# Value products of a masked attention layer from fp16 halves, with the softmax's division moved behind them

**Profiler page.** The page is one execution under the profiler, slowest core; times in us unless marked ns, Lnnn a source line. Parts: engine busy times, 40 slices in busy tenths (PEclk is TensorE's granted clock), DMA queues, the critical chain, the costliest instruction groups (busy, mean ns, idle before and its releaser), DMA issues.

```text
span 4140.6 us, 79278 instructions
## 1 busy us (share of the span) xinstructions
PE 4068.8 (98%) x30720; PEld 2491.1 (60%) x30720; DVE 3046.9 (74%) x5662; ACT 2620.6 (63%) x4874; POOL 894.2 (22%) x1285
## 2 busy tenths in 40 slices
PE   5999999999999999999999999999999999999998
PEld 3665666656666565665656666566665666656664
DVE  6767777777777777777777777777767777677777
ACT  4766666666666666666666666666666656666664
POOL 3004022040221303213031130311204022040221
PEclk9999999999999999999999999999999999999999
DMA  3001010010100101000010000101001010010100
GB/s 140 1 1 52 11 39 24 1 62 1 44 19 6 57 1 44 19 29 34 1 47 16 34 29 1 49 14 34 29 1 49 14 39 24 1 62 1 40 13 21
DMA packets 56722, 114.92 MB, mean 28 GB/s; under 512 B 4768, under 2 KB 4768, under 8 KB 56352
## 3 DMA queue, kind: packets, MB, share of 16 engines
q1 hardware_dynamic: 56352, 109.86, 7.6%
HBM read 76.28 MB, written 33.55 MB: 27 GB/s over the span
## 4 chain that ended last, share of the span: by engine, by line
PE 94%; DVE 2%; ACT 2%; issue 1%; DMA 0%; POOL 0%; SPq 0%; DVEq 0%; POOLq 0%; ACTq 0%
PE ps_f L395 30%; PE ps_t L365 23%; PE ps_o L378 22%; PE ps_s L351 17%; ACT probs L730 1%; PE ps_t L435 1%; ACT pt L718 1%; DVE ps_s L506 1%; DVE probs L498 0%; DVE ht_lo L518 0%; PE ps_s L395 0%; ACT q_hi L708 0%; DVE q_lo L537 0%; DMA w_stage<-in_L_gnn_w_qkv 0%; DVE w_stage L684 0%
## 5 line engine op out<-in xcount | busy, mean ns | idle before, releaser
L718 ACT ACTIVATE pt<-ps_t 128x512 f32<-128x512 f32 x2048 | 1105.6, 593 | 996.0 <-PE ps_t L365 996.0
L506 DVE CUSTOM_DVE_ANT_0 ps_s<-ps_s,mask,score_scale 128x1024 f32<-128x1024 f32 x1024 | 1278.2, 1290 | 376.1 <-PE ps_s L351 370.0
L730 ACT ACTIVATE probs<-ps_s,neg_max 128x1024 f32<-128x1024 f32 x1024 | 1143.5, 1117 | 334.9 <-PE ps_t L365 320.7
L365 PE MATMUL ps_t<-ident,probs 128*128 128x128 f32 x8192 | 1103.2, 277 | 13.4 <-DVE ht_lo L518 5.3
L365 PEld LDWEIGHTS ps_t<-ident,probs 128*128 128x128 f32 x8192 | 908.0, 141 | 333.9 <-issue 257.3
L378 PE MATMUL ps_o<-pt,v 128*64 128x256 f32 x8192 | 996.8, 385 | 1.0 <-DVE ot_lo L513 1.0
L498 DVE TENSOR_SCALAR probs<-probs,inv_sum 128x1024 f32<-128x1024 f32 x1024 | 790.2, 772 | 35.8
L378 PEld LDWEIGHTS ps_o<-pt,v 128*64 128x64 f32 x8192 | 543.0, 136 | 393.8 <-issue 172.2
L496 DVE RECIPROCAL inv_sum<-row_sum 128x1 f32<-128x1 f32 x1024 | 167.9, 164 | 497.0 <-ACT probs L730 467.6
L816 POOL TENSOR_TENSOR o_aff<-o_mv,eps 128x1 f32<-128x1 f32 x128 | 28.0, 219 | 1893.4 <-DVE o_mv L550 1893.4
L351 PE MATMUL ps_s<-k_hi,q_lo 64*128 64x512 f16 x2048 | 393.9, 381 | 2.4 <-ACT probs L730 2.3
(11 more groups left out here) (106 smaller groups left out, 3879.8 us busy)
## 6 DMA issues: line engine op xcount, KB each, us to landing
xt<-in_x SPq DMA_DIRECT2D x128, 256.0 KB, 3.5
w_stage<-in_x SPq DMA_DIRECT2D x32, 1024.0 KB, 6.9
out<-xt SPq DMA_DIRECT2D x120, 256.0 KB, 2.0
pt<-in_adj SPq DMA_DIRECT2D x2, 2048.0 KB, 10.5
w_stage<-in_L_gnn_w_qkv SPq DMA_DIRECT2D x4, 768.0 KB, 8.3
out<-w_stage SPq DMA_DIRECT2D x8, 256.0 KB, 2.0
v<-in_L_gnn_w_proj SPq DMA_DIRECT2D x1, 1024.0 KB, 15.0
bias_b<-in_L_gnn_b_proj SPq DMA_DIRECT2D x1, 256.0 KB, 15.1
```

Of the source, the lines that this page charges most:

```text
L365: last = nc.tensor.transpose(ps_t[:, half, i, :], probs[:, h, t * P:(t + 1) * P], ident[:])
L506: nc.vector.tensor_tensor_reduce(ps_s[:, h, :], ps_s[:, h, :], mask[:, j, :], score_scale[:], HUGE, ALU.add, ALU.min, neg_max[:, h:h + 1]) ...
L718: nc.scalar.activation(pt[:, c, h, half * 4:half * 4 + 4, col:col + P], ps_t[:, half, :, :], ACT.Copy).then_inc(pt_ready, 1)
L730: nc.scalar.activation(probs[:, h, :], ps_s[:, h, :], ACT.Exp, bias=neg_max[:, h:h + 1], scale=-1.0, accum_out=row_sum[:, h:h + 1]).then_i ...
```

**Timings so far.**

| | before |
|---|---|
| time, median of 3 runs | 4141.69 us (4140.37 to 4142.34) |
| the profiled execution's own time | 4142.37 us |
| its span | 4140.6 us |
| granted TensorE clock, mean | 0.999 |
| TensorE (PE) busy | 4068.8 us, 98% |
| VectorE (DVE) busy | 3046.9 us, 74% |
| ScalarE (ACT) busy | 2620.6 us, 63% |
| GpSimd (POOL) busy | 894.2 us, 22% |
| chain that ended last | PE 94%, DVE 2%, ACT 2%, issue 1% |

**Computes.**

```
h = relu(layernorm(x))                        # x: (16, 1024, 512) fp32
qkv = (h @ w_qkv).reshape(b, n, 3, 8, 64).transpose(2, 0, 3, 1, 4)
q, k, v = qkv[0], qkv[1], qkv[2]
attn = einsum('bhnd,bhmd->bhnm', q, k) * 64 ** -0.5
attn = softmax(where(adj == 0, -inf, attn))   # adj: (1024, 1024)
o = einsum('bhnm,bhmd->bhnd', attn, v).transpose(0, 2, 1, 3).reshape(b, n, d)
o = o @ w_proj + b_proj
ln = (o - mean(o)) * rsqrt(var(o) + 1e-5) * ln_gamma + ln_beta
return x + o + ln
```

**Patch.** The value matrix and the transposed probabilities are kept as fp16 high and low halves, and the value product is made of three fp16 products (low by high, high by low, high by high) in place of one in fp32. ScalarE writes the high half of each transposed bank, scaled by 2^14, and VectorE then writes the low half from the same bank; only then is the bank free. The probabilities are transposed without having been divided by their row sums: VectorE takes both heads' reciprocals in one instruction, a transfer of single elements writes them to DRAM as rows, two more transfers read each head's row back, spread over 64 partitions, and VectorE multiplies the value products' result by it. GpSimd takes over the low half of the heads' output. On VectorE a slot's unit and statistics now stand ahead of its masks, and masks and low halves alternate; ScalarE's copies and exponentials alternate; TensorE's transposes of the hidden states move behind those of the second head. GpSimd's steps for the output tiles and the next batch's statistics are spread over the slots.

```diff
+P_SCALE = 2.0 ** 14
...
-        v = sb("v", [P, 2, TILES, 2 * P], F32)
+
+        v = sb("v", [P, 2, 2, TILES, 2 * P], F16)
         probs = sb("probs", [P, 2, N], F32)
-        pt = sb("pt", [P, 2, 2, TILES, 2 * P], F32)
+        pt = sb("pt", [P, 2, 2, 2, TILES, 2 * P], F16)
...
-        row_sum = sb("row_sum", [P, 2], F32)
-        inv_sum = sb("inv_sum", [P, 2], F32)
+        row_sum = sb("row_sum", [P, RING, 2], F32)
+        inv_sum = sb("inv_sum", [P, 2, 2, 2], F32)
+        inv_b = sb("inv_b", [P, 2, 2 * P], F32)
+        o_f = sb("o_f", [P, 2, 2 * P], F32)
         x_st = sb("x_st", [P, 2, 6], F32)
         x_mv = sb("x_mv", [P, 2, 2], F32)
...
@@ -162,7 +166,9 @@
         product_bits = sb("product_bits", [P, 2], I32)
         score_scale = sb("score_scale", [P, 1], F32)
         proj_scale = sb("proj_scale", [P, 1], I32)
-        adj_stage = pt[:].rearrange("p a h t n -> p (a h t n)").rearrange("p (t n) -> p t n", t=TILES)
+        adj_stage = pt[:].rearrange("p a e h t n -> p (a e h t n)").bitcast(F32).rearrange("p (t n) -> p t n", t=TILES)
...
@@ -292,10 +301,31 @@
                 sp.wait_ge(out_ready, b * TILES + t + 1)
                 sp.dma_start(out_tiles[b * TILES + t], xt[:, r, :]).then_inc(out_stored[r], 16)
 
+            def turn_sums(n):
+
+                sp.wait_ge(inverted, 2 * n + 2)
+                since(sp, inv_back, 32 * (n - 1))
+                with nc.allow_non_contiguous_dma("one element for each row"):
+                    sp.dma_start(inv_rows[n % 2].rearrange("h (s p) -> p (h s)", p=P),
+                                 inv_sum[:, n % 2].rearrange("p h s -> p (h s)")).then_inc(inv_out, 16)
+
+            def spread_sums(n):
+
+                sp.wait_ge(inv_out, 16 * (n + 1))
+                since(sp, o_scaled, n - 1)
+                for h in range(2):
+                    sp.dma_start(inv_b[h * HD:(h + 1) * HD, n % 2, :],
+                                 inv_rows[n % 2, h:h + 1, :].broadcast_to([HD, 2 * P])).then_inc(inv_back, 16)
+
             def batch(b, first, last):
                 if first:
                     sp.wait_ge(w_ready, KT)
                 for s in range(SLOTS):
+                    n = (b * SLOTS + s) // 2
+                    if s % 2 == 0 and n >= 1:
+                        turn_sums(n - 1)
+                    if s % 2 and n >= 1:
+                        spread_sums(n - 1)
                     if s in STORE_AT and not first:
                         store(b - 1, STORE_AT[s])
                     if s in LOAD_AT:
...
                 m = 2 * g + h
-                pe.wait_ge(probs_ready, m + 1)
+                pe.wait_ge(exp_ready, m + 1)
                 for half in range(2):
                     since(pe, pt_ready, 2 * m - 1 + half)
                     if ht_last is not None:
@@ -369,14 +401,16 @@
                 n = (b * PAIRS + w) * CHUNKS + c
                 if part == 0:
                     pe.wait_ge(pt_ready, 8 * (n + 1))
-                    since(pe, ot_ready, n)
+                    since(pe, o_scaled, n)
                 if c == 0 and w % 2 == 0:
                     pe.wait_ge(read["v"], (b * 2 + w // 2) * 4 + 2 * part + 2)
                 for t in range(4 * part, 4 * part + 4):
-                    for h in range(2):
-                        col = (w % 2) * P + h * HD
-                        last = nc.tensor.matmul(ps_o[h * HD:(h + 1) * HD, :], v[:, w // 2, t, col:col + HD],
-                                                pt[:, c % 2, h, t, :], start=(t == 0), stop=(t == TILES - 1))
+                    for ve, pe_ in ((1, 0), (0, 1), (0, 0)):
+                        for h in range(2):
+                            col = (w % 2) * P + h * HD
+                            last = nc.tensor.matmul(ps_o[h * HD:(h + 1) * HD, :], v[:, w // 2, ve, t, col:col + HD],
+                                                    pt[:, c % 2, pe_, h, t, :], start=(t == 0 and ve == 1),
+                                                    stop=(t == TILES - 1 and ve == pe_))
                 if part == 1:
                     last.then_inc(heads_ready, 1)
...
@@ -445,22 +479,19 @@
                     if first and s == SLOTS - 2:
                         pe.wait_ge(w_ready, KT + 1)
                     scores(b, s)
+                    ht_before = None if last else HT_AT.get(s - 1)
                     if behind:
-                        transposes(g - 1, 0)
+                        transposes(g - 1, 0, None if ht_before is None else (b + 1) * TILES + ht_before + 1)
                     if here:
                         do(here[0], 0, 2, b + here[1], before, ps_f[:])
+                    if behind:
+                        transposes(g - 1, 1)
+                    if here:
+                        do(here[0], 1, 2, b + here[1], None, ps_f[:])
                     if ht is not None:
                         for i in range(2):
-                            pe.wait_ge(pt_ready, 2 * (2 * (g - 1)) + i + 1)
+                            pe.wait_ge(pt_ready, 2 * (2 * (g - 1) + 1) + i + 1)
                             h_transposes(b + 1, ht + i, x_next[:, ht + i, :], ps_t[:, i].rearrange("p a n -> p (a n)"))
-                        if here:
-                            do(here[0], 1, 2, b + here[1], None, ps_f[:])
-                        transposes(g - 1, 1, (b + 1) * TILES + ht + 1)
-                    else:
-                        if behind:
-                            transposes(g - 1, 1)
-                        if here:
-                            do(here[0], 1, 2, b + here[1], None, ps_f[:])
                     if here:
                         before = (here[0], b + here[1])
...
         def _(dve):
-            def normalise(g, h):
-                m = 2 * g + h + 1
-                dve.wait_ge(exp_ready, m)
-                nc.vector.reciprocal(inv_sum[:, h:h + 1], row_sum[:, h:h + 1]).then_inc(inverted, 1)
-                dve.wait_ge(inverted, m)
-                nc.vector.tensor_scalar(probs[:, h, :], probs[:, h, :], inv_sum[:, h:h + 1],
-                                        None, ALU.mult).then_inc(probs_ready, 1)
+            def invert_sums(g):
+
+                dve.wait_ge(exp_ready, 2 * g + 2)
+                since(dve, inv_out, 16 * (g // 2 - 1))
+                nc.vector.reciprocal(inv_sum[:, g // 2 % 2, :, g % 2], row_sum[:, g % RING, :]).then_inc(inverted, 1)
+
+            def low_transposed(g, h, j, chunk):
+                c, col = j // 2 % 2, j % 2 * P
+                for half in range(2):
+                    tiles = slice(half * 4, half * 4 + 4)
+                    dve.wait_ge(pt_high, 2 * (2 * g + h) + half + 1)
+                    nc.vector.scalar_tensor_tensor(
+                        out=pt[:, c, 1, h, tiles, col:col + P], in0=ps_t[:, half, :, :], scalar=P_SCALE,
+                        in1=pt[:, c, 0, h, tiles, col:col + P], op0=ALU.mult, op1=ALU.subtract).then_inc(pt_ready, 1)
 
             def mask_and_max(g, h, j, first_window):
                 if first_window and h == 0:
...
-            def low_heads(b, w, c):
-                n = (b * PAIRS + w) * CHUNKS + c + 1
-                dve.wait_ge(ot_high, n)
-                rows = slice(c * 2 * P, (c + 1) * 2 * P)
-                nc.vector.tensor_tensor(ot_lo[:, w, rows], ps_o[:], ot_hi[:, w, rows], ALU.subtract).then_inc(ot_ready, 1)
+            def scale_heads(n):
+                dve.wait_ge(heads_ready, n + 1)
+                dve.wait_ge(inv_back, 32 * (n + 1))
+                since(dve, ot_ready, n - 1)
+                nc.vector.scalar_tensor_tensor(out=o_f[:, n % 2, :], in0=ps_o[:], scalar=1.0 / P_SCALE,
+                                               in1=inv_b[:, n % 2, :], op0=ALU.mult,
+                                               op1=ALU.mult).then_inc(o_scaled, 1)
 
             def low_ht(b, t, bank):
                 dve.wait_ge(high["ht"], b * TILES + t + 1)
...
+                    tiles = slice(2 * i, 2 * i + 2)
+                    nc.vector.scalar_tensor_tensor(
+                        out=v[:, half, 1, tiles, :], in0=bank.rearrange("p (e n) -> p e n", e=2), scalar=OUT_OF_PSUM,
+                        in1=v[:, half, 0, tiles, :], op0=ALU.mult, op1=ALU.subtract).then_inc(read[kind], 1)
 
             def o_statistics(t, n):
...
@@ -573,21 +616,14 @@
                 for s in range(SLOTS):
                     g = b * SLOTS + s
                     prior = unit_before(s, first, last)
+                    behind = s > 0 or not first
+                    j, chunk = (s - 1) % TILES, b * (SLOTS // 2) + (s - 1) // 2
+                    if behind:
+                        invert_sums(g - 1)
+                    if s % 2 and g >= 5:
+                        scale_heads((g - 5) // 2)
                     if prior:
                         take(prior[0], b + prior[1], ps_f[:])
-                    if s % 2:
-                        c = (s - 5) // 2
-                        if c >= 0:
-                            low_heads(b, c // CHUNKS, c % CHUNKS)
```

(147 more changed lines are left out.)

**Predicted.** The prediction took TensorE to bound the kernel, with VectorE nearly without slack; savings of about 9 us per batch over 28 ordinary and 4 hidden-state-transpose slots, 150 us in all, gave 3990 us, range 3890 to 4110 us.

**After the run.** The kernel now needs 0.62% more time.

The changed kernel took 4167.94 us (median of 4 runs, 4166.02 to 4168.73) against 4142.01 us of the kernel before, a ratio of 1.0062 with a 95% interval of 1.0047 to 1.0077. It is slower by 26 us, or 0.6%. The profiled execution has a span of 4165.8 us at a mean granted clock of 0.997.

What follows compares the result with a forecast made beforehand.

Steps and rivals of the forecast that it cites:

- 9 us taken off a batch: Whole batch: 28 ordinary slots and 4 with hidden-state transposes together save about 9 us, 150 us in all.
- The value products: TensorE's value products per slot: 12 times 256 columns take about 1.40 us or somewhat less, against 1.88 us before.
- A VectorE eviction for each low half: VectorE gains four evictions per slot, each like the hidden states' 0.683 us one, 2.7 us together.
- A light slot: Slots without statistics or projections to handle: estimated at 7.4 us each, against 7.79 us before.
- a TensorE sum of 7.3 us: TensorE's slot after the change: 7.3 us, against about 7.1 us of VectorE work in a stretch with projections.
- Slots with statistics or projections: Slots where statistics or projections are handled: estimated at 7.5 us, with VectorE having nearly no slack.
- The reciprocals' transfers: Reciprocal sums sent through memory: some two slots of slack, costing only a few microseconds in the tail.
- Slots with hidden-state transposes: Four slots per batch: only 0.1 us gained, since these transposes now wait for the second head's low halves.
- The strongest way to slower: VectorE's in-order queue, alternating high and low copies: slot a latency loop of about 8.0 us, 4240 us; slower 0.09.

**Why the prediction failed.**

The forecast was 3990 us, faster, with a range from 3890 to 4110 us; the kernel took 4167.94 us, slower than the one before (4142.01 us). The main cause of the measured outcome is that odd slots lost 0.46 us each while even ones gained only 0.25 us, for two reasons: VectorE's masks stand behind statistics and standardisation (with these alone put behind the masks and low halves the kernel took 4032.25 us), and while the reciprocals are written in 4-byte pieces TensorE's semaphores come late (with 16-byte pieces alone it took 4093.50 us). With both edits it took 4011.72 us, 130 us faster than the kernel before. Ordinary even slots, which have neither loss, take 7.53 us. Per batch the terms are these, and they close within 0.5 us:

| us per batch | |
|---|---|
| kernel before | 254.2 |
| value products, 32 times 0.45 | -14.4 |
| second head's transposes wait for the bank, about 28 times 0.20 | +5.6 |
| masks behind statistics and standardisation, 250.42 - 244.97 | +5.5 |
| irregular losses, nearly all late semaphores, 255.28 - 250.42 | +4.9 |
| sum; measured | 255.8; 255.3 |

The forecast had 9 us taken off a batch, about 245 us. The value products and the bank together gave just about that; the order and the irregular losses are the 10 us between 245 and 255.

Point by point:

- *The value products would take about 1.40 us in place of 1.88 us.* Right: 1.43 us. The sum took off 0.48 us per slot, and 0.45 us came. The reason given, that as many columns are streamed as in the score products, bears out: those take 1.40 us.
- *A VectorE eviction for each low half costs what the one for the hidden states costs, 0.68 us.* Right: 682 ns, and VectorE's busy time rose by 384 us.
- *A light slot would take 7.4 us, from a TensorE sum of 7.3 us.* The sum was right, since without VectorE's low halves a slot takes 7.33 us, but it left out a wait inside TensorE's own chain: the second head's transposes need banks that VectorE now frees last. They went from 0.87 to 1.07 us, and a slot took 7.53 us. The 0.1 us that the forecast had added for VectorE's waits covered half of it.
- *Slots with statistics or projections would take 7.5 us.* This is the step that failed first. It was a sum of VectorE's busy times against a TensorE slot, with a tenth put on top, while what counts is the work that stands between the end of one slot's low halves and the next mask. There, in the odd slots, the head scaling waits for the value product, and with the unit's low half and the standardisation or statistics it put the mask 1.82 to 3.05 us behind that product's end, where 1.55 us would have cost nothing. Odd slots with such work took 7.8 to 9.0 us without any disturbance, and with the statistics put behind the masks the regular loss was gone though VectorE did the same work. The forecast named low halves, reciprocals and unit evictions ahead of the next mask, not the statistics or the head scaling, and gave slots with statistics 0.1 us over light ones.
- *A slower standardisation was not forecast.* It went from 541 to 817 ns in the mean in the changed kernel, and back to 539 ns when it was put behind the masks. The longer ones are those that meet one of GpSimd's larger instructions: 963 ns beside the low half of the heads' output, 1068 ns beside the addition of beta, and 539 ns for the rest. At most 1.6 us of a batch hang on it, of the 5.5 us that the order cost. In one instance it runs from 2159.53 to 2160.49 us, and GpSimd's low half of the heads' output from 2159.55 to 2160.22 us. The Trainium skill, SBUF — State Buffer, "Who interferes with whom", says that a VectorE instruction of this kind and a GpSimd one can exclude each other from a shared pair of ports; the trace agrees that VectorE's instruction is slow when the two meet, and no run here shows that the ports are the reason.
- *The reciprocals' transfers have two slots of slack and cost only a few microseconds.* The slack was right (they landed 11.4 us ahead of use in the median, and VectorE waited for them in only two of 256 chunks, 9.8 us in all). The price was wrong: without the transfers the kernel took 4094.68 us, 73 us less. A transfer was costed by who waits for it; this one cost by what it did to TensorE's semaphores, far more than by VectorE's wait for it.
- *Slots with hidden-state transposes would gain 0.1 us.* They gained 0.5 us (9.13 to 8.64 us). This error went the other way and hid some 25 us of the rest over the run.
- *The strongest way to slower was a slot that becomes a latency loop of 8.0 us, 4240 us in all.* The direction was that of the odd slots (8.23 us on average), but the even ones stayed at TensorE's rate. It had been given 0.09.

**What to carry to other kernels.**

When work moves to an engine with spare time, add up what stands between the last result it gives and the next one that the bounding engine needs; total busy time says little (VectorE at 83% let TensorE set the pace in one order, and the other order took 136 us longer, or 82 us with the late semaphores out of both). A buffer that two engines now read in turn is freed by the second, and its wait, here 0.20 us per slot, can sit inside the bounding engine's chain even when both engines have time. And look at how many pieces a transfer is made of: 2 KB in 512 pieces, for which the other engines hardly ever waited, cost 1.8% of the run.

**What the hardware showed that was not expected.**

TensorE's semaphore updates came late, by 0.4 to more than 4 us and 90 to 100 us in all, in a kernel that writes 2 KB to DRAM in 4-byte pieces once every two slots, and in none of the four kernels without such writes (the kernel before, the one without these transfers and the two with 16-byte pieces). Between a product and its late update TensorE's later instructions are recorded at their usual distances (no gap above 0.31 us behind any of the value products with a late update), and the ends of products are modelled, so whether the products ran late or only their semaphores did is open; the clock does not explain it, since the granted clock is at its lower level (1.2 GHz) for only three stretches of 3.4 us between the first slots and the last. The Trainium skill, SBUF — State Buffer, "Who interferes with whom", says "DMA never contends with a compute engine"; the page speaks of SBUF's ports, and no run here shows whether these transfers meet TensorE there or elsewhere; that a transfer can hold up a compute engine is what the times say, 4167.94 against 4093.50 us. The Trainium skill, DMA: Bandwidth & Descriptors, "Rules for kernel authors", says that a strided last dimension becomes one descriptor per element and should be made contiguous; the packets agree, 98,304 fewer when four elements go together.
